# A decoder layer kernel: last attention turn reordered, convolution factors moved to turn 14, last down product in two column parts

## The edit

- In turn 14, `convw_factors()` (scale and split the convolution weights) is called before `rope(b + 1, 2)`, with a wait for the third projection, whose weights lie where its output goes. It was called after the last low part of the convolution's input.
- In turn 15, VectorE does the second mask and maximum ahead of the first residual half, then the second normalisation, the second residual half, the first low part of oT, `scale_x(1)`, the second low part, `integers_x(0)` and the first norm. ScalarE rounds x after both high parts of oT. TensorE transposes xq between the two halves of the output product, not ahead of them.
- In phase 2's last turn, the down product runs all 22 tiles for columns 0 to 511, then all 22 for the rest. The add, the statistics, the last scaling and the store are done for each half.

```diff
--- before.py
+++ after.py
@@ -471,6 +471,12 @@
                     load_sims(i + 2)
                     sp.wait_ge(pair_free[0], i * 4 + 5)
                     load_x1(i + 2)
+                if isinstance(i, int) and i == B - 1:
+                    for c in range(2):
+                        half = slice(c * HALF, (c + 1) * HALF)
+                        sp.wait_ge(out_ready, B + c)
+                        sp.dma_start(out[i][:, half], y[:, half]).then_inc(out_stored, 16)
+                    return
                 sp.wait_ge(out_ready, i + 1)
                 sp.dma_start(out[bass.ds(i, 1)].rearrange("o s d -> s (o d)"), y[:]).then_inc(out_stored, 16)
 
@@ -479,7 +485,7 @@
                 turn2(i, True)
             turn2(B - 2, False)
             turn2(B - 1, False)
-            sp.wait_ge(out_stored, 16 * B)
+            sp.wait_ge(out_stored, 16 * (B + 1))
 
         @block.tensor
         def _(pe):
@@ -634,9 +640,9 @@
                     prob_T(1)
                     pe.wait_ge(pj_free[1], pj_out(b - 1) + 1)
                     pv(1)
+                    out_proj(b, 0, OB)
                     xq_T(0, 0)
-                    for c in range(2):
-                        out_proj(b, c, OB)
+                    out_proj(b, 1, OB)
                     return
                 if isinstance(b, int) and b == 0:
                     qk_T(0)
@@ -711,16 +717,31 @@
                     ins.then_inc(trh_full[w], 1)
                 if not (isinstance(i, int) and i == 0):
                     pe.wait_ge(acc_free, i)
-                for t in range(IT):
+                def down(t, c):
+                    return nc.tensor.matmul(ps[:, AC + c], hT[:, t], down8[:, t, c * HALF:(c + 1) * HALF],
+                                            start=(t == 0), stop=(t == IT - 1))
+
+                def hT_wait(t):
                     if t in (0, 12):
                         for w in range(2):
                             pe.wait_ge(trh_free[w], i * 2 + (1 if t == 0 else 2))
                         apart(pe)
-                    if t == 19 and has_next:
+
+                if not has_next:
+                    for t in range(IT):
+                        hT_wait(t)
+                        ins = down(t, 0)
+                    ins.then_inc(acc_full, 1)
+                    for t in range(IT):
+                        ins = down(t, 1)
+                    ins.then_inc(acc_full, 1)
+                    return
+                for t in range(IT):
+                    hT_wait(t)
+                    if t == 19:
                         xq_T(i + 1, i * 4 + 4)
                     for c in range(2):
-                        ins = nc.tensor.matmul(ps[:, AC + c], hT[:, t], down8[:, t, c * HALF:(c + 1) * HALF],
-                                               start=(t == 0), stop=(t == IT - 1))
+                        ins = down(t, c)
                 ins.then_inc(acc_full, 1)
 
             pe.wait_ge(ffn_in, 16 * 8)
@@ -877,8 +898,6 @@
                 if first_cut:
                     sign_chunk(0)
                 exps(1)
-                if not has_next:
-                    round_x(0)
                 abs_chunk(1)
                 sign_chunk(1)
                 oT_high_part(0)
@@ -896,6 +915,7 @@
                     conv_high_part(0, 1)
                 oT_high_part(1)
                 if not has_next:
+                    round_x(0)
                     ctx_square()
                 if has_next:
                     v_chunk(b + 1, 0)
@@ -1205,16 +1225,16 @@
                     mask_max(0)
                     norm_sums(x2n)
                     normalise(0)
+                    mask_max(1)
                     dve.wait_ge(xres_loaded, b * 16)
                     residual_half(b - 1, 0, OB, xres, undo_out[:, 0:1])
-                    mask_max(1)
+                    normalise(1)
+                    s = residual_half(b - 1, 1, OB, xres, undo_out[:, 0:1])
+                    oT_low_part(0)
                     scale_x(1)
-                    s = residual_half(b - 1, 1, OB, xres, undo_out[:, 0:1])
-                    normalise(1)
+                    oT_low_part(1)
                     integers_x(0)
-                    oT_low_part(0)
                     first_norm(b - 1, xres, s)
-                    oT_low_part(1)
                     xqT_out(0)
                     ctx_norms()
                     dve.wait_ge(xres_last_loaded, 16)
@@ -1282,6 +1302,9 @@
                     thresholds()
                 cut_chunk(0)
                 normalise(1)
+                if prelude:
+                    dve.wait_ge(pj_full[0], pj_uses(b + 1, 2) + 1)
+                    convw_factors()
                 rope(b + 1, 2)
                 if prelude:
                     dve.wait_ge(set_up2, 2)
@@ -1303,7 +1326,6 @@
                 oT_low_part(1)
                 if prelude:
                     conv_low_part(0, 2)
-                    convw_factors()
                     ctx_dots()
                     st.wait(st.done(nc.vector.tensor_copy(undo_out[:], undo[:, 0, 1:2])))
                     st.wait(st.done(nc.vector.tensor_copy(undo[:, 0], undo[:, 1])))
@@ -1440,6 +1462,22 @@
                     scale_x(i * 2 + 2)
                     integers_x(i + 1)
                     xqT_out(i * 4 + 4)
+                if not has_next:
+                    dve.wait_ge(out_stored, i * 16)
+                    dve.wait_ge(x2_copied, i + 1)
+                    for c in range(2):
+                        half = slice(c * HALF, (c + 1) * HALF)
+                        dve.wait_ge(acc_full, B + c)
+                        st.wait(st.done(nc.vector.scalar_tensor_tensor(out=y[:, half], in0=ps[:, AC + c], scalar=hscale[:, 1:2],
+                                                                       in1=x2c[:, half], op0=ALU.mult, op1=ALU.add)))
+                        s = st.done(nc.vector.bn_stats(stats2[:, c], y[:, half]))
+                    st.wait(s)
+                    apart(dve)
+                    st.wait(st.done(nc.vector.bn_aggr(mv2[:], stats2[:].rearrange("p a b -> p (a b)"))))
+                    nc.vector.tensor_scalar(rstd2[:, 0:1], mv2[:, 1:2], EPS_LN, None, ALU.add).then_inc(var2_ready, 1)
+                    for c in range(2):
+                        norm_out(y[:, c * HALF:(c + 1) * HALF], 2 * B).then_inc(out_ready, 1)
+                    return
                 dve.wait_ge(acc_full, i + 1)
                 dve.wait_ge(out_stored, i * 16)
                 dve.wait_ge(x2_copied, i + 1)
@@ -1448,7 +1486,7 @@
                     .then_inc(acc_free, 1)
                 dve.wait_ge(acc_free, i + 1)
                 norm_sums(y)
-                norm_out(y[:], i * 2 + 3 if has_next else 2 * B).then_inc(out_ready, 1)
+                norm_out(y[:], i * 2 + 3).then_inc(out_ready, 1)
 
             turn2(0, True)
             with dve.Fori(1, B - 1) as i:
```

## The program it belongs to

```python
# x, ctx: (16, 128, 1024) f32; 16 heads of 64; FFN width 2752
def attn(x):     # rope on q and k, causal softmax
    q, k, v = x @ w_q.T, x @ w_k.T, x @ w_v.T
    return softmax(mask(rope(q) @ rope(k).T) / 8) @ v @ w_out.T
def xattn(feature, embedding, weight):     # channels are the 128 rows
    sim = cosine similarity, over rows, of each column of embedding
          with its left neighbour, itself and its right neighbour
    return sum over k of weight[:, :, k] @ (feature shifted by k - 1) * sim[k]
def ffn(x):      # activations rounded to 8 bits a row, weights ternary
    return bitlinear(silu(bitlinear(x, w_gate)) * bitlinear(x, w_up), w_down)
x = layernorm(x + attn(x))
x = layernorm(x + xattn(x, ctx))
x = layernorm(x + ffn(x))
```

## The kernel as it stood

| | |
|---|---|
| median of 3 runs | 1440.04 us (1439.71 to 1444.51) |
| the profiled execution | 1439.17 us, its span 1437.3 us |
| PE busy | 1373.8 us (96%) |
| DVE busy | 1063.1 us (74%) |
| ACT busy | 616.9 us (43%) |
| POOL busy | 236.7 us (16%) |
| last attention turn (TensorE) | from 825.46 us; phase 2 begins at 867.27 us |
| granted TensorE clock, 847 to 850 us | 1.00, PE busy 0.99 of 3.00 us |
| the same, 850 to 853 us | 0.53, PE busy 1.97 of 3.00 us |
| the same, 853 to 856 us | 0.50, PE busy 2.52 of 3.00 us |
| the same, 867 to 886 us | 1.00, PE busy 19.00 of 19.00 us |
| after the last matmul, 1430 to 1437 us | PE 0.00, DVE 3.31, POOL 0.54 us busy |

### Profiler output for the unedited kernel

How to read it: one execution, slowest core, us unless ns; L and a number is a source line. 1 busy time by engine, 2 the same in 40 slices (tenths; PEclk the granted TensorE clock), 3 DMA queues, 4 the chain that set the end, 5 groups by cost and what they waited for, 6 DMA issues and landing times. The chain is left out here.

```text
span 1437.3 us, 23276 instructions
## 1 busy us (share of the span) xinstructions
PE 1373.8 (96%) x7560; PEld 693.6 (48%) x7560; DVE 1063.1 (74%) x1847; ACT 616.9 (43%) x1205; POOL 236.7 (16%) x270
## 2 busy tenths in 40 slices
PE   7878999999999999999999989999999999999996
PEld 3434555455545545554554544444444444444443
DVE  4985565455478677778877768888888888888884
ACT  7666654565455455545545442222222222222221
POOL 0222212213122221222222221000000000000000
PEclk9988999999999999999999999999999999999999
DMA  9505344363534434453443583222222222222200
GB/s 381 206 20 185 133 161 156 127 208 128 174 120 152 162 114 167 145 179 121 142 170 110 138 284 102 74 73 73 73 73 73 73 73 73 73 73 73 75 26 17
DMA packets 63571, 178.92 MB, mean 124 GB/s; under 512 B 15360, under 2 KB 26672, under 8 KB 63536
## 3 DMA queue, kind: packets, MB, share of 16 engines
q1 hardware_dynamic: 63536, 178.48, 38.0%
HBM read 153.02 MB, written 25.43 MB: 124 GB/s over the span
## 5 line engine op out<-in xcount | busy, mean ns | idle before, releaser
L500 PE MATMUL ps<-weights,xT 128*128 128x512 f16 x2112 | 473.6, 381 | 6.4 <-ACT v L753 3.0
L500 PEld LDWEIGHTS ps<-weights,xT 128*128 128x128 f16 x2112 | 204.7, 98 | 244.1 <-issue 14.2
L694 PE MATMUL ps<-weights 128*128 128x512 fp8e4 (+1 forms) x1536 | 300.0, 357 | 0.0
L694 PEld LDWEIGHTS ps<-weights 128*128 128x128 bf16 x1536 | 146.9, 98 | 154.8
L942 ACT ACTIVATE weights<-ps,xscale 128x512 f32<-128x512 f32 x96 | 61.7, 643 | 251.7 <-PE ps L694 251.7
L500 PE MATMUL ps<-weights 128*128 128x512 f16 x768 | 168.6, 379 | 0.4 <-DVE weights L1169 0.4
L722 PE MATMUL ps<-weights 128*128 128x512 fp8e4 x704 | 157.3, 380 | 0.0
L809 ACT ACTIVATE prob<-prob,negmax,undo 128x128 f32<-128x128 f32 x256 | 122.7, 482 | 7.4 <-DVE negmax L1155 7.4
L500 PEld LDWEIGHTS ps<-weights 128*128 128x128 f16 x768 | 75.1, 98 | 90.6 <-DVE weights L1169 0.7
L1492 POOL TENSOR_TENSOR rstd<-rstd,expo 128x1 f32<-128x1 f32 x32 | 17.8, 557 | 535.7 <-DVE rstd L1052 535.7
L722 PEld LDWEIGHTS ps<-weights 128*128 128x128 bf16 x704 | 67.7, 98 | 76.0 <-issue 0.4
(11 more groups left out here) (160 smaller groups left out, 1814.9 us busy)
## 6 DMA issues: line engine op xcount, KB each, us to landing
wch<-w_ffn SPq DMA_DIRECT2D x96, 688.0 KB, 4.3
wch<-sim_scratch SPq DMA_DIRECT2D x96, 128.0 KB
ternary_scratch<-tern SPq DMA_DIRECT2D x48, 172.0 KB, 1.9
ctx<-ctx SPq DMA_DIRECT2D x16, 512.0 KB
wo_raw<-x_scratch SPq DMA_DIRECT2D x16, 512.0 KB, 3.3
out<-k SPq DMA_DIRECT2D x16, 512.0 KB, 2.7
x_in<-xT_in SPq DMA_DIRECT2D x15, 512.0 KB, 6.8
weights<-x SPq DMA_DIRECT2D x15, 512.0 KB, 10.7
```

What stands on the lines that cost most here:

```text
L500: ins = nc.tensor.matmul(ps[:, bank], partsT[:, a, t], weights[:, t, w, half * HALF:(half + 1) * HALF], start=(t == 0 and a + w == 0), sto ...
L694: ins = nc.tensor.matmul(ps[:, 2 * w + a, 0:n], xqT[:, t], w8m[:, t, at:at + n], start=(t == 0), stop=(t == KT - 1))
```

## Forecast, written ahead of the run

TensorE was taken to wait three times for VectorE in the last attention turn, with a tail after the last matmul. Gains 1.3 + 2.8 + 1.4 = 5.5 us, less about 0.6 for low clock: 4.9, giving 1435.1 us (1432.8 to 1437.6).

## Measured

Run time stayed within half a per cent, down by 0.31%.

The kernel after takes 1435.98 us (median of 13 runs, 1433.22 to 1438.69) against 1440.67 us (13 runs, 1438.45 to 1444.51) before, run beside it. The ratio is 0.9969, with a 95% interval of 0.9959 to 0.9979: 4.5 us less, with 3.0 to 5.9 us in the interval.

What follows compares the result with a forecast made beforehand.

Steps and rivals of the forecast that it cites:

- overrun of 0.5 us: Turn 14: the factors' series of about 1.9 us, awaiting the GpSimd maximum, outlasts VectorE's idle time, delaying one projection.
- fall of the clock: Last attention turn: TensorE's clock may fall again in the new gap, 1 to 2 us less gain; about 0.6 us deducted.
- The factors of the convolution weights: Made earlier, in VectorE's 3.85 us idle time: the convolution's 1.81 us wait goes, less some 0.5 us; net about 1.3 us.
- The last attention turn: Reordered: the 2.69 us wait goes, output product starts about 3.5 us earlier, about 0.6 us goes to transposes; net 2.8 us.
- the new wait: Ahead of the output product: TensorE waits about 2 us because scaling x stands between the two low parts of oT.
- The case given for a slower kernel: Half clock for the whole output product (another 5 us) and turn 14's overrun growing to 2 us: about 1441 us.
- The tail: After the last matmul: halved add and statistics, 0.75 + 0.69 us, gain 1.1 us; store in halves perhaps 0.3 us more.

## Looking back

### Why the prediction was right

The likeliest time given was 1435.1 us, with a range of 1432.8 to 1437.6, and a move of under 0.5% was called the likeliest by far; measured were 1435.98 us after and 1440.67 us before, ratio 0.9969 (0.9959 to 0.9979). The main cause: in three places TensorE, or at the very end the whole core, had stood waiting for VectorE in a series that nothing else could hide, and in the two profiles the change takes 1.80 us (ahead of the convolution), 1.26 us (from the convolution to phase 2, the FFN) and 1.37 us (after the last matmul) out of them. These three add up to 4.43 us, where the ratio gives 4.5. That they meet so closely is partly luck: the interval is 3.0 to 5.9 us, and in the same two profiles the down matmuls ahead of the last add took 0.66 us more and the FFN work 0.17 us less, so that all stages behind the first 820 us together give 3.94 us.

The mechanism forecast was right in its three parts, but the sum of 4.9 us held two wrong sizes of opposite sign: an overrun of 0.5 us that did not come, and a fall of the clock that was counted with 0.6 us and cost 1.64.

- **The factors of the convolution weights.** They scale and split these weights for the first convolution, and were moved into the attention turn before it (turn 14). The forecast was 1.3 us: a wait of 1.81 us that goes, less an overrun of 0.5 us in turn 14, because the factors need a maximum over the partitions from GpSimd that would come late. The wait went, and the time from the last projection to the convolution fell from 8.04 to 6.24 us; with that move alone it was the same 6.24 us, and the kernel took 1437.35 us against 1440.52 (ratio 0.9964 to 1.0000). The overrun was the step that failed. It was read off GpSimd's row: its next operation came only at 811.19 us, and the maximum was taken to last until then. After the change VectorE began the factors at 809.49 us, while GpSimd's next operation came at 812.23; so the maximum had been there well before GpSimd went on. The factors ended at 811.38 us, with 2.21 us of VectorE's idle time left. The term was mis-sized: 1.80, not 1.3.
- **The last attention turn.** Forecast: the output product starts about 3.5 us sooner, 0.6 us of it goes to the transposes of xq (the rounded x of the first FFN batch) inside the product, and the clock may fall in the new wait and take 1 to 2 us. Measured from the convolution's start, the product starts at 25.26 us in place of 28.54, 3.28 us sooner; the transposes put 0.4 us between the halves; and the clock fell to 0.50, so that the first half of the product took 6.98 us and not 5.34, 1.64 us more. Phase 2 starts 1.26 us sooner. With this order alone it was 1.18 us, and the slow half was there again (7.04 us). With TensorE kept busy by idle transposes in its waits, the same half took 5.36 us at a granted clock of 1.00. The fall was named in the forecast but counted with 0.6 us, as a matter of chance; it came in both profiles with the bare wait. The failed step is that weight. It took back 1.0 us more than was counted, twice what the missing overrun had left over, so the two errors partly cancel in the total: that is luck.
- **The case given for a slower kernel.** It put the cost of half clock over the whole output product at 5 us. The 48 matmuls of that product took 10.58 us in the kernel before, nearly all of them at full clock, so half clock over all of them would cost about 10.6 us more, twice that: an estimate from this row. The case did not come.
- **What the new wait is made of.** The forecast put all of the 2 us ahead of the output product down to the scaling of x. The wait was 1.90 us, but after the last product of attention ended at 850.91 us ScalarE still had to make the high part of its result (to 851.54), and VectorE the low part (0.68 us); the scaling held VectorE until 852.07, so it accounts for 0.53 us and this series for the rest.
- **The old order is not one number either.** The same code from the convolution to phase 2 took 38.96 and 38.91 us in two profiles and 38.16 in a third, in which the clock fell only after the second transposes of the probabilities (1.09 us for eight, against 1.97). So the gain of the new order is 0.4 to 1.3 us, by when the clock falls. In the two kernels compared, half clock cost 2.2 us before (three small groups of matmuls) and 1.64 us after (half of the output product).
- **The tail.** Forecast 1.4 us, of which 1.1 from the add and the statistics being halves and 0.3 from the store. From the add after the last matmul to the end it takes 6.36 us against 7.73; with the tail alone 6.66 against 8.04 in another run of the old tail that has the same small stall (0.46 us behind the statistics). That is 1.37 to 1.38 us. The split was a little off: 1.27 us of it lies between the add and the last scaling and 0.10 between that scaling and the end in the first pair, 1.13 and 0.25 in the second. In the profile after, 0.66 us is lost again among the 44 matmuls ahead (10.68 against 10.02 us), but with the old tail and the new attention order they took 10.63 us as well: so the column halves are not needed to explain it. The clock is half just ahead of these matmuls in all six profiles, and when it comes back differs.

On the clock, the Trainium skill ("TensorE: Matmul & The Clock Gate", Part 1) states that an idle TensorE falls to 1.2 GHz, half its 2.4 GHz, and that the number of slow matmuls at the start of one and the same kernel differs from run to run. The traces agree on the levels: 0.50 and 1.00 are the two at which the clock stays. They show such a difference late in a kernel too: after the same wait of 2.69 us, the same eight transposes took 1.97 us in two profiles and 1.09 in a third.

### What to carry to other kernels

When one wait is removed from a series that goes TensorE, ScalarE, VectorE, TensorE, look at what the waits that are left do to the clock: here, behind three small waits (0.54, 0.98 and 1.90 us), the matmuls that followed ran at half clock for a while, and that cost 1.64 us. Eighteen idle transposes in those waits brought the clock back to 1.00 and phase 2 forward by 1.11 us, though the time of the whole kernel (1433.98 us) doesn't tell this apart from the change by itself (1435.98 us). Judge parts of 1 to 2 us by stages between fixed operations of the trace: the same first 820 us differed by 8 us between profiles, while the FFN's 552 us agreed within 0.32. And the tail after the last matmul has nothing to overlap with, so splitting the last product by columns took half of the add and of the statistics off the end, 1.13 us of 2.57, without a cost in the matmuls that these runs can show.

### What the runs showed that was not expected

- The next limit is near. The load of the FFN weights (gate, up and down; TensorE waits for all of it before its first FFN matmul) is issued 6.8 us after the convolution's start in every one of these kernels. With TensorE's waits filled with idle transposes it was issued from 839.45 us, and TensorE was held for it by 0.35 us until 869.23: about 29.8 us. In the kernel after it was issued from 834.35 us, which by the same length ends near 864.1 us, 1.1 us before phase 2 began at 865.25; the transfers' busy share indeed falls there, from 0.98 in 863.5 to 864.0 us to 0.37 in the half microsecond after. So at most about 1.1 us more could have been had from the last turn without an earlier load; that is an estimate from these two runs.
- Moving the factors also brought that load forward by 1.83 us (it is issued 13.04 us after the last projection's start, against 14.87), since the stores of the cosines that precede it wait for a reduction that stood behind the factors in VectorE's stream (827.39 us after, 828.18 before, with the last projection at 821.31 and 820.27). So a move on VectorE set when a transfer began, and with it how soon phase 2 can begin.
